# A field-attention kernel on one core: first tile's pairs in four field blocks, last tile's softmax in two parts

## Chip, cores and metric

One core of a Trainium2 chip. The time is the device time of one execution in microseconds; the median of 3 runs of the kernel before is 655.96 (655.63 to 656.03).

## What is computed

For 512 batch rows, 33 fields of 128 numbers each are gathered from tables by index. All 528 pairs of fields are multiplied element by element; each product goes through a 128x128 layer with bias and relu, a dot product with the row's `gnn` vector gives a score, and a softmax over the 528 scores weights the sum of the products. A three-layer net (512, 256, 1) follows.

```python
row, col = np.triu_indices(33, k=1)
inner = x[:, row] * x[:, col]                                   # 512 x 528 x 128
fm = relu(einsum('bpd,ad->bpa', inner, attn_W) + attn_b)
scores = einsum('ba,bpa->bp', gnn, fm)
attn_output = einsum('bp,bpd->bd', softmax(scores), inner) * 100.0
h = concatenate([gnn, attn_output, gnn], axis=1)
h = maximum(h @ W_top1 + b_top1, 0.0)
h = maximum(h @ W_top2 + b_top2, 0.0)
y = h @ W_top3
```

## The kernel before

The batch is four tiles of 128 rows. A tile's gathers (33 indirect DMAs that POOL issues, L265) put fields side by side in `rows`, batch row on the partition. TensorE transposes each field (L561), in groups of four (`XFIELDS`), and ScalarE copies a group to `emb` (L424), where the 128 numbers of a field lie on the partitions and each batch row has its 33 fields in a run, followed by a repeat of the first 16 (L431). So pair (i, i + s) for s = 1 to 16 is a shifted read of one run, and a ring of 33 x 16 shifts gives the 528 pairs.

The main loop has 128 slots, 32 a tile, each for four batch rows (k, k + 32, k + 64, k + 96) and their 2112 pair columns:

- VectorE multiplies (`products`, L294) into one of two buffers `prod`.
- TensorE multiplies the first 174 pairs of each row by the weights as they are (`direct`, L580, 2 matmuls of 348 columns in plain fp32). The other 354 are split into a high part, which ScalarE makes (`high_part`, L467), and a low part, VectorE (`low_part`, L313); three matmuls on each of three banks (`split`, L595, 472 columns) give the same product.
- ScalarE applies bias and relu (L473, L481, L485) into `fm_x` (four buffers) and `fm_y` (three).
- TensorE adds up the scores, for two slots at a time (`score`, L617): four matmuls side by side on strips of 32 output columns, one for each batch row. Their weights are a 32-column window of `diag`, which is zero but for the row's `gnn` vector, so a row's scores come out on a partition of its own.

Each engine has its instructions in an order written out by hand. TensorE's order in slot n:

```python
direct(n + 1)
if t < TILES - 1 and k in X_SLOTS: transposes(j, AUX)      # next tile's fields
if t > 0 and k in Y_SLOTS: y_multiply(t - 1, ...)          # last tile's output
split(n)
if n % 2 == 0 and n > 0: score(n // 2 - 1)
```

After a tile's last scores ScalarE copies them out in slot 1 of the next tile, VectorE takes the maximum in slot 2, ScalarE the exponentials in slot 3, VectorE scales in slot 4 (L352 to L360) and folds the wrapped half of the ring, which makes of the scores a 33 x 33 triangle `square`. SyncE stores it to DRAM (L203) and loads it back block-diagonally (`y_loads`, L219, L222): four batch rows are stacked into one 128x128 matrix `ymat`, and `y_multiply` (L628) multiplies four stacks a slot, in eight of the tile's slots (`Y_SLOTS`). VectorE multiplies by `emb` (L325) and adds up (L333).

Before the loop all 33 fields of the first tile are gathered, transposed and copied; VectorE waits for all copies, and makes the first two products in two pieces, the columns whose fields have come first (L294, 768 and 1344 elements). After the loop TensorE runs the net for the first 384 rows while the last tile's softmax, store and loads run; then it multiplies the last tile's 32 stacks (L704), VectorE works on eight stacks at a time (L399, L407), and the net for the last 128 rows follows (L658, L668, L676).

## Time and profile before

| | before |
|---|---|
| median of 3 runs | 655.96 us |
| profiled execution, its time | 655.3 us |
| its span, first to last instruction | 653.5 us |
| TensorE busy | 606.0 us (93%) |
| VectorE busy | 556.2 us (85%) |
| ScalarE busy | 515.4 us (79%) |
| POOL busy | 209.1 us (32%) |
| chain that ended last, by engine | PE 91%, POOL 4%, issue 2% |

The shares are averages over three stages: the gathers of the first tile, the loop, and the tail. Matmul records overlap, since they are pipelined; a slot's length is read from the starts of like instructions in two slots. A record "x4" merges four instructions in a row.

### The profile page before, as it was taken

To read this page: it belongs to the slowest core of one execution; us is meant where nothing else is said; L and a number is where in the kernel's file an instruction comes from. 1 tells how busy PE (TensorE), PEld (TensorE's weight loads), DVE (VectorE), ACT (ScalarE), POOL (GpSimd) and SP (SyncE) were. 2 spreads that over 40 slices of the span, in tenths; PEclk is the share of its full clock that TensorE was granted. 3 is DMA by queue.
4 is the path that set the end of the run, shared out by engine and by line. 5 is a ranking of instruction groups with operands and counts; after the bars stand their busy time and mean duration, and the time that the engine had idled before them with its cause. 6 is when DMAs were issued, how large, how long until landed. Compare 5 with 4: busy or idle time off the path is not lost.

```text
span 653.5 us, 10699 instructions
## 1 busy us (share of the span) xinstructions
PE 606.0 (93%) x4177; PEld 426.2 (65%) x4177; DVE 556.2 (85%) x340; ACT 515.4 (79%) x614; POOL 209.1 (32%) x143
## 2 busy tenths in 40 slices
PE   2229999999999999999999999999999999999995
PEld 1116676666666677677766777676766777677665
DVE  2028999899999999999999999999999999999525
ACT  2327899998889989998789989988789788878631
POOL 6765888488882667650000000000000000000200
PEclk9999999999999999999999999999999999999998
DMA  2123111311114221214000110001002800010020
GB/s 62 53 74 118 37 30 33 145 27 32 33 33 170 67 70 44 55 49 150 0 1 36 41 42 22 20 21 22 2 1 68 236 21 21 21 42 2 1 65 1
DMA packets 40467, 32.10 MB, mean 49 GB/s; under 512 B 22433, under 2 KB 35873, under 8 KB 39906
## 3 DMA queue, kind: packets, MB, share of 16 engines
q1 hardware_dynamic: 35618, 14.37, 8.7%
q0 software_dynamic: 4800, 17.05, 8.2%
q8 instruction: 34, 0.56, 0.4%
q14 instruction: 15, 0.12, 0.1%
HBM read 20.85 MB, written 10.55 MB: 48 GB/s over the span
## 4 chain that ended last, share of the span: by engine, by line
PE 91%; POOL 4%; issue 2%; DVE 1%; DMA 1%; ACT 1%; DVEq 0%
PE pp L595 38%; PE pp L580 26%; PE pp L617 19%; POOL rows L265 4%; PE pp L628 3%; PE pp L561 2%; PE pp L658 1%; PE pp L668 1%; DVE prod L399 1%; PE pp L704 1%; DVE zT L407 1%; DMA rows<-in_tbl_dram,ids_sb 0%; DMA ids_sb<-in_ids_dram 0%; PE pp L676 0%; DVE prod L294 0%
## 5 line engine op out<-in xcount | busy, mean ns | idle before, releaser
L294 DVE TENSOR_TENSOR prod<-emb 128x2112 f32<-128x2112 f32 (+2 forms) x130 | 302.0, 2324 | 48.3 <-ACT emb L424 37.6
L265 POOL DMA_INDIRECT rows<-in_tbl_dram,ids_sb x132 | 202.5, 1534 | 79.8 <-issue 36.6
L313 DVE TENSOR_TENSOR low<-prod,high 128x1416 fp32r<-128x1416 f32 x128 | 208.5, 1629 | 18.5 <-ACT high L467 17.6
L580 PE MATMUL pp<-prod,wT 128*128 128x348 f32 x512 | 181.2, 476 | 3.2 <-DVE prod L294 2.2
L467 ACT ACTIVATE high<-prod 128x1416 fp32r<-128x1416 f32 x128 | 179.5, 1403 | 1.7 <-DVE prod L294 1.7
L595 PE MATMUL pp<-high,w_hi 128*128 128x472 f32 x384 | 170.6, 444 | 0.0
L481 ACT ACTIVATE fm_y<-pp,attn_b_sb 128x944 f32<-128x944 f32 x128 | 134.1, 1048 | 41.6 <-PE pp L595 41.6
L595 PE MATMUL pp<-high,w_lo 128*128 128x472 f32 x384 | 144.8, 377 | 0.0
L595 PE MATMUL pp<-low,w_hi 128*128 128x472 f32 x384 | 144.8, 377 | 0.0
L580 PEld LDWEIGHTS pp<-prod,wT 128*128 128x128 f32 x512 | 92.4, 191 | 71.1 <-issue 41.5
L473 ACT ACTIVATE fm_x<-pp,attn_b_sb 128x696 f32<-128x696 f32 x128 | 107.9, 843 | 34.6 <-PE pp L580 34.4
L274 POOL MEMSET emb<- 128x4096 f32 x1 | 3.5, 3522 | 316.4 <-DVE zT L333 316.4
L617 PE MATMUL pp<-fm_y,diag 128*32 128x354 f32 x1024 | 99.7, 460 | 0.0
L485 ACT ACTIVATE fm_y<-pp,attn_b_sb 128x472 f32<-128x472 f32 x128 | 84.6, 661 | 0.0
L595 PEld LDWEIGHTS pp<-high,w_hi 128*128 128x128 f32 x384 | 72.5, 189 | 16.2 <-issue 1.3
L595 PEld LDWEIGHTS pp<-high,w_lo 128*128 128x128 f32 x384 | 72.7, 189 | 15.3 <-issue 0.2
L595 PEld LDWEIGHTS pp<-low,w_hi 128*128 128x128 f32 x384 | 72.3, 188 | 10.6
L617 PE MATMUL pp<-fm_x,diag 128*32 128x174 f32 x1024 | 62.8, 317 | 1.1 <-ACT fm_y L485 1.1
L424 ACT ACTIVATE emb<-pp 128x512 f32<-128x512 f32 (+1 forms) x36 | 37.0, 1029 | 28.0 <-PE pp L561 28.0
L617 PEld LDWEIGHTS pp<-fm_x,diag 128*32 128x32 f32 x1024 | 26.7, 108 | 43.7 <-issue 43.4
L561 PE MATMUL pp<-ident,rows 128*128 128x128 f32 x132 | 24.6, 313 | 30.9 <-DMA rows<-in_tbl_dram,ids_sb 30.9
L561 PEld LDWEIGHTS pp<-ident,rows 128*128 128x128 f32 x132 | 18.2, 159 | 41.3 <-DMA rows<-in_tbl_dram,ids_sb 34.5
(53 smaller groups left out, 223.8 us busy)
## 6 DMA issues: line engine op xcount, KB each, us to landing
rows_scratch<-rows POOLq DMA_DIRECT2D x4, 2048.0 KB, 6.6
yrows<-rows_scratch SPq DMA_DIRECT2D x24, 256.0 KB
rows<-in_tbl_dram,ids_sb POOLq DMA_INDIRECT x132, 3.1
square_scratch<-square SPq DMA_DIRECT2D x4, 528.0 KB, 2.7
ymat<-square_scratch SPq DMA_DIRECT2D x96, 16.0 KB
rows<-in_W_top_dram SPq DMA_DIRECT2D x1, 768.0 KB, 4.6
rows<-in_W_top_dram SPq DMA_DIRECT2D x1, 512.0 KB, 5.7
emb<-square_scratch SPq DMA_DIRECT2D x4, 128.0 KB, 3.8
```

Source lines behind the costliest of these rows:

```text
L265: pool.indirect_dma_start(out=rows[:, f, :], out_offset=None, in_=tables[f], in_offset=bass.IndirectOffsetOnAxis(ap=ids_sb[:, t, f:f + 1], ...
L294: return nc.vector.tensor_tensor(o, a, b, ALU.mult)
L313: nc.vector.tensor_tensor(low[:, s, :].rearrange("p (c g i) -> p c g i", c=YBANKS, g=QUAD), src, high[:, s, :].rearrange("p (c g i) -> p c ...
L424: nc.scalar.activation(dst, src, ACT.Copy).then_inc(s_copied, 1)
L467: nc.scalar.activation(high[:, s, :].rearrange("p (c g i) -> p c g i", c=YBANKS, g=QUAD), src, ACT.Copy).then_inc(s_high, 1)
L473: nc.scalar.activation(fm_x[:, n % 4, :].rearrange("p (c m) -> p c m", c=XBANKS), pp[:, 0:XBANKS, 0:QUAD * XB], ACT.Relu, bias=attn_b_sb[: ...
L481: nc.scalar.activation(fm_y[:, n % 3, 0:first].rearrange("p (c m) -> p c m", c=YBANKS - 1), pp[:, XBANKS:AUX - 1, 0:QUAD * YB], ACT.Relu, ...
L485: nc.scalar.activation(fm_y[:, n % 3, first:YCOLS], pp[:, AUX - 1, 0:QUAD * YB], ACT.Relu, bias=attn_b_sb[:, 0:1]).then_inc(s_reluy, 1)
L561: last = nc.tensor.transpose(pp[:, bank, c * TILE:(c + 1) * TILE], rows[:, XFIELDS * j + c, :], ident[:, :])
L580: last = nc.tensor.matmul(pp[:, c, 0:QUAD * XB].rearrange("p (g i) -> p g i", g=QUAD), wT[:, :], rhs, start=True, stop=True)
L595: last = nc.tensor.matmul(pp[:, XBANKS + c, 0:cols], w[:, :], p[:, s, c * cols:(c + 1) * cols], start=(a == 0), stop=(a == 2))
L617: last = nc.tensor.matmul(pp[32 * g:32 * g + 32, bank, 0:pairs].rearrange("p (c i) -> p c i", c=banks), diag[n // STRIP % 2][:, at:at + 32 ...
```

## The change

The first tile's 33 fields are taken as two blocks of 17, 0 to 16 and 16 to 32. Its 528 pairs become four sets: the pairs inside the first block (a ring of 17, 136 pairs), the pairs of fields 0 to 15 with 17 to 24 and with 25 to 32 (two crossed sets of 16 x 8 = 128), and the ring of the second block (136). Each set has eight slots, each slot 16 batch rows, so the first tile keeps 32 slots. `emb[0]` gets two runs of 25 for each batch row. Fields are gathered and transposed in groups of 4, 4, 4, 4, 1, 4, 4, 4, 4 (`GROUPS0`); the first product waits for the first five. The other groups are transposed in slots 2, 3, 5 and 7, their repeats made in slots 9 and 11, and the next tile's groups come from slot 10 on, where they came from slot 6 on.

```diff
+RING = FIELDS // 2 + 1
+HALVES = RING // 2
+SIDE = RING - 1
+WHOLE = Shape(QUAD, PAIRS, 87, 118)
+RINGED = Shape(4 * QUAD, RING * HALVES, 23, 30)
+CROSSED = Shape(4 * QUAD, SIDE * HALVES, 22, 28)
+GROUPS0 = ((0, 4), (4, 4), (8, 4), (12, 4), (16, 1), (17, 4), (21, 4), (25, 4), (29, 4))
+BEFORE = 5
+P_SLOTS = (2, 3, 5, 7)
+P_REPEAT_SLOTS = (9, 11)
...
+                if n >= QUADS:
+                    w, dims_a, dims_b, first = WIDE, [[0, SHIFTS], [1, FIELDS]], [[1, SHIFTS], [1, FIELDS]], 1
+                elif sh is RINGED:
+                    w, dims_a, dims_b, first = WIDE0, [[0, HALVES], [1, RING]], [[1, HALVES], [1, RING]], 1
+                    at = 0 if n < PHASE else BLOCK
+                else:
+                    w, dims_a, dims_b, first = WIDE0, [[1, SIDE], [0, HALVES]], [[0, SIDE], [1, HALVES]], \
+                        BLOCK + 1 + HALVES * (n // PHASE - 1)
...
+                if n == 0:
+                    dve.wait_ge(s_copied, 1 + BEFORE)
+                    dve.wait_ge(s_emb, REPEATS // 2)
+                elif n == PHASE:
+                    dve.wait_ge(s_copied, PRO - 2)
+                elif n == 2 * PHASE:
+                    dve.wait_ge(s_copied, PRO)
+                elif n == 3 * PHASE:
+                    dve.wait_ge(s_emb, REPEATS)
```

In all tiles a slot's four rows are now consecutive (4k to 4k + 3); `fm_x` and `fm_y` become one `fm` with four buffers, row after row, and the scores of a row are taken in two halves of 264 columns rather than in 174 and 354. In the first tile a slot of 16 rows takes four times four score matmuls of 136 or 128 columns. The weight windows of the first tile are made anew for every second slot (16 small copies on ScalarE, where four were).

```diff
+                    for r in range(0, sh.rows, QUAD):
...
+                        for c in range(sh.pairs // width):
...
+                            for g in range(QUAD):
+                                row, at = row_of(n) + r + g, n % 4 * SLOT_COLS + (r + g) * sh.pairs + c * width
+                                rhs = AP(tensor=fm, offset=at, ap=[[4 * SLOT_COLS, 128], [1, width]])
```

On TensorE, before the loop and around slot 2 of the first tile, before (the names: `rows` gathered fields, `prod` products, `fm_x`, `fm_y` relu outputs):

```order
L561 MATMUL pp<-ident,rows 128x128 x33
L580 MATMUL pp<-prod,wT 128x348 x4
...
L617 MATMUL pp<-fm_x,diag 32x174 x4
L617 MATMUL pp<-fm_y,diag 32x354 x4
L617 MATMUL pp<-fm_x,diag 32x174 x4
L617 MATMUL pp<-fm_y,diag 32x354 x4
L580 MATMUL pp<-prod,wT 128x348 x2
L595 MATMUL pp<-high,w_hi 128x472
```

and now:

```order
L731 MATMUL pp<-ident,rows 128x128 x17
L749 MATMUL pp<-prod,wT 128x368 x4
...
L795 MATMUL pp<-fm,diag 32x136 x32
L749 MATMUL pp<-prod,wT 128x368 x2
L731 MATMUL pp<-ident,rows 128x128 x4
L764 MATMUL pp<-high,w_hi 128x480
```

17 transposes stand ahead of the first direct product where 33 did, the other 16 stand in the loop, and two slots' scores are 32 instructions where they were 16.

The softmax of the first tile has two rings and two crossed sets to scale, folds the two rings, and copies them into the square. On VectorE, between two low parts in slot 4 of the second tile, before:

```order
L352 RECIPROCAL inv_total<-total 128x1
L357 TENSOR_SCALAR square<-expd,inv_total 128x16x33
L360 TENSOR_TENSOR square<-square 128x16x16
L313 TENSOR_TENSOR low<-prod,high 128x1416
L294 TENSOR_TENSOR prod<-emb 128x2112
```

and now (`gnn_sb` and `zT` serve as the rings' scratch, `ytmp` as the square):

```order
L460 RECIPROCAL inv_total<-total 128x1
L455 TENSOR_SCALAR gnn_sb<-expd,inv_total 128x8x17
L455 TENSOR_SCALAR zT<-expd,inv_total 128x8x17
L455 TENSOR_SCALAR ytmp<-expd,inv_total 128x16x8 x2
L487 TENSOR_TENSOR gnn_sb<-gnn_sb 128x8x8
L487 TENSOR_TENSOR zT<-zT 128x8x8
L490 COPY ytmp<-gnn_sb 128x16x16
L490 COPY ytmp<-zT 128x16x16
L412 TENSOR_TENSOR low<-prod,high 128x1416
L386 TENSOR_TENSOR prod<-emb 128x2112
```

Three operations became nine, ahead of the same low part. The clearing that stood in slot 2 is gone for this tile.

The last tile's scores are copied out a first time after 20 of its 32 slots (`CUT`), and the softmax of these 80 rows runs at the distances of a tile's end (slots 21 to 24). The stacks of the tile ahead move to slots 8, 10, ... 22, and the last tile's first five groups of four stacks are multiplied in slots 27 to 31. The other 48 rows have the second softmax after the loop; 12 stacks are left for the tail, in three parts of four.

```diff
+CUT = 20
+CUT_EVENTS = CUT * QUAD // YROWS
+Y_SLOTS = ((),) + ((9, 11, 15, 17, 21, 23, 27, 29),) * (TILES - 2) \
+    + (tuple(8 + 2 * j for j in range(YEVENTS)) + tuple(range(QUADS - CUT_EVENTS, QUADS)),)
+TAIL = TILE - CUT * QUAD
+TSTACKS = TAIL // STACK
+TPARTS = TAIL // YROWS
...
+            store_square(TILES - 1)
+            for j in range(CUT_EVENTS):
+                y_loads(TILES - 1, j)
+            sp.wait_ge(s_y, YEVENTS * (TILES - 1) + CUT_EVENTS)
+            store_square(TILES)
```

On SyncE's queue, from the last loads of the third tile on, before:

```order
L219 DMA yrows<-rows_scratch 128x4x128
L222 DMA ymat<-square_scratch 32x4x32 x4
L203 DMA square_scratch<-square 128x1056
L246 DMA emb<-square_scratch 32x32x32 x4
L248 DMA out_dram<-ytmp 1x512
```

and now:

```order
L284 DMA yrows<-rows_scratch 128x4x128
L287 DMA ymat<-square_scratch 32x4x32 x4
L267 DMA square_scratch<-square 4x32x1056
L284 DMA yrows<-rows_scratch 128x4x128
L287 DMA ymat<-square_scratch 32x4x32 x4
...
L267 DMA square_scratch<-square 4x32x1056
L314 DMA emb<-square_scratch 32x12x32 x4
L316 DMA out_dram<-ytmp 1x512
```

The pair of loads L284, L287 stands five times behind the first store. A second store comes behind them, and each of the last four loads brings 12 blocks where it brought 32.

## Rows read from the trace of the kernel before

**Rows 1.** Windows: busy us (x instructions) of PE, PEld, DVE, ACT, POOL; clock, DMA

```profile
48.00:150.00 102.00, 99.99 (x653) 69.50 (x654) 93.60 (x48) 91.84 (x106) 75.63 (x43) 1.00 0.20 69
```

**Rows 2.** Timeline (start us, us, engine, line): direct products, last tile's slots 26, 28, 30

```profile
588.84 1.45 PE L580 MATMUL pp<-prod,wT 128*128 128x348 f32 x4
...
597.19 1.45 PE L580 MATMUL pp<-prod,wT 128*128 128x348 f32 x4
...
606.45 0.85 PE L580 MATMUL pp<-prod,wT 128*128 128x348 f32 x2
```

**Rows 3.** Timeline: direct products either side of one transpose group, first tile

```profile
100.52 1.45 PE L580 MATMUL pp<-prod,wT 128*128 128x348 f32 x4
...
109.29 1.15 PE L580 MATMUL pp<-prod,wT 128*128 128x348 f32 x3
```

**Rows 4.** Timeline: from the gathers to the loop's first matmuls

```profile
24.74 1.12 PE L561 MATMUL pp<-ident,rows 128*128 128x128 f32 x4 [3.84 <-DMA rows<-in_tbl_dram,ids_sb]
...
46.31 0.47 PE L561 MATMUL pp<-ident,rows 128*128 128x128 f32 x1 [0.53 <-DMA rows<-in_tbl_dram,ids_sb]
...
47.25 3.03 DVE L294 TENSOR_TENSOR prod<-emb 128x1344 f32<-128x1344 f32 x2 [3.29 <-ACT emb L424]
...
48.96 2.66 PE L580 MATMUL pp<-prod,wT 128*128 128x348 f32 x4 [2.17 <-DVE prod L294]
```

**Rows 5.** Groups by shape: busy us, mean ns of one, idle before

```profile
L294 DVE TENSOR_TENSOR prod<-emb 128x2112 f32<-128x2112 f32 x126 | 297.1, 2358 | 10.7
...
L424 ACT ACTIVATE emb<-pp 128x512 f32<-128x512 f32 x32 | 35.4, 1107 | 28.0 <-PE pp L561 28.0
...
L360 DVE TENSOR_TENSOR square<-square 128x256 f32<-128x256 f32 x4 | 2.6, 641 | 0.1
```

**Rows 6.** Timeline of PE: score matmuls of one slot, and the next slot's first

```profile
337.29 0.78 PE L617 MATMUL pp<-fm_y,diag 128*32 128x354 f32 x8
...
337.89 0.48 PE L617 MATMUL pp<-fm_x,diag 128*32 128x174 f32 x8
...
338.18 0.78 PE L617 MATMUL pp<-fm_y,diag 128*32 128x354 f32 x8
```

**Rows 7.** Timeline: VectorE's softmax of the first tile, and the direct product behind

```profile
208.76 0.15 DVE L352 RECIPROCAL inv_total<-total 128x1 f32<-128x1 f32 x1
...
210.30 1.62 DVE L313 TENSOR_TENSOR low<-prod,high 128x1416 fp32r<-128x1416 f32 x1
...
212.03 2.36 DVE L294 TENSOR_TENSOR prod<-emb 128x2112 f32<-128x2112 f32 x1
...
214.46 1.43 PE L580 MATMUL pp<-prod,wT 128*128 128x348 f32 x4
...
216.03 2.36 DVE L294 TENSOR_TENSOR prod<-emb 128x2112 f32<-128x2112 f32 x1
```

**Rows 8.** Timeline of SyncE's queue after the second tile's softmax

```profile
354.74 0.34 SPq L203 DMA_DIRECT2D square_scratch<-square  x1
359.29 0.38 SPq L219 DMA_DIRECT2D yrows<-rows_scratch  x1
...
361.69 0.43 SPq L219 DMA_DIRECT2D yrows<-rows_scratch  x1
```

**Rows 9.** The page's DMA issues: KB each, median us to landing

```profile
emb<-square_scratch SPq DMA_DIRECT2D x4, 128.0 KB, 3.8
```

**Rows 10.** Timeline of the tail: 32 stacks, VectorE on them, the matmuls behind

```profile
633.92 7.31 PE L704 MATMUL pp<-emb 128*128 128x128 f32 x64
635.91 1.22 DVE L399 TENSOR_TENSOR prod<-emb,pp 128x1024 f32<-128x1024 f32 x1 [10.90 <-PE pp L704]
...
643.75 2.34 DVE L407 TENSOR_REDUCE zT<-prod 128x32 f32<-128x1024 f32 x2
...
646.14 1.96 PE L658 MATMUL pp<-zT,rows 128*128 128x128 f32 x8 [4.91 <-DVE zT L407]
```

**Rows 11.** Windows, end of the tail; the clock is the sixth figure after the span

```profile
646.10:649.00 2.90, 2.86 (x14) 2.86 (x15) 0.00 (x0) 1.47 (x4) 0.00 (x0) 0.54 0.00 0
```

More of the change, by code:

```diff
@@ L125, in field_attention_tower @@
         s_zero = sem("s_zero")
+        s_first = [sem(f"s_first{i}") for i in range(len(GROUPS0))]
         s_field = [sem(f"s_field{i}") for i in range(XEVENTS)]
@@ L148, in field_attention_tower @@
         s_band = sem("s_band")
+        s_fold0 = sem("s_fold0")
         s_square = sem("s_square")
@@ L362, in _ @@
[L362 to L369 removed]
+                if u > 0:
+                    dve.wait_ge(s_square_out, 16 * u)
+                    nc.vector.memset(wrapped, 0.0).then_inc(s_clear, 1)
@@ L370, in _ @@
+            for n in range(AHEAD):
+                product(n)
             low_part(0)
@@ L563, in transposes, with first_transposes @@
                 last.then_inc(s_xpose, 1)
-            for j in range(XEVENTS):
-                pe.wait_ge(s_field[j], 16 * group_size(j))
-                if j >= 2:
-                    pe.wait_ge(s_copied, j)
-                transposes(j, XBANKS + j % 2)
+            def first_transposes(g, bank):
+                f, n = GROUPS0[g]
+                pe.wait_ge(s_first[g], 16 * n)
+                for c in range(n):
+                    last = nc.tensor.transpose(pp[:, bank, c * TILE:(c + 1) * TILE], rows[:, f + c, :], ident[:, :])
+                last.then_inc(s_xpose, 1)
+            for g in range(BEFORE):
+                if g >= 2:
+                    pe.wait_ge(s_copied, g)
+                first_transposes(g, XBANKS + g % 2)
             pe.wait_ge(s_split_w, 3)
-            pe.wait_ge(s_copied, PRO)
+            pe.wait_ge(s_copied, 1 + BEFORE)
             def direct(n):
+                sh = shape(n)
                 pe.wait_ge(s_prod, n + 1)
@@ L609, in score @@
                 for n in (2 * m, 2 * m + 1):
-                    first, end = n % QUADS == 0, n % QUADS == QUADS - 1
-                    for bank, fm, pairs, banks, b in ((SCX, fm_x, XPAIRS, XBANKS, XB), (SCY, fm_y, YPAIRS, YBANKS, YB)):
-                        slots = 4 if bank == SCX else 3
-                        for g in range(QUAD):
-                            at = 32 + 32 * (QUAD * (n % STRIP) + g) - n % QUADS
-                            rhs = AP(tensor=fm, offset=(n % slots) * QUAD * pairs + g * b,
-                                     ap=[[slots * QUAD * pairs, 128], [QUAD * b, banks], [1, b]])
-                            last = nc.tensor.matmul(
-                                pp[32 * g:32 * g + 32, bank, 0:pairs].rearrange("p (c i) -> p c i", c=banks),
-                                diag[n // STRIP % 2][:, at:at + 32], rhs,
-                                start=first, stop=end)
+                    pe.wait_ge(s_relux, n + 1)
@@ new lines, in score @@
+                    pe.wait_ge(s_reluy, n + 1)
+                    sh, phase, width = shape(n), PHASE if n < QUADS else QUADS, min(shape(n).pairs, PAIRS // 2)
+                    for r in range(0, sh.rows, QUAD):
+                        first = r == 0 and (n % phase == 0 or n == cut)
+                        end = r == sh.rows - QUAD and (n % phase == phase - 1 or n == cut - 1)
+                        for c in range(sh.pairs // width):
+                            if n >= QUADS:
+                                bank, col = SCX + c, 0
+                            else:
+                                bank = SCY if n >= 3 * PHASE else SCX
+                                col = 0 if n // PHASE in (0, 3) else RINGED.pairs + CROSSED.pairs * (n // PHASE - 1)
+                            for g in range(QUAD):
+                                row, at = row_of(n) + r + g, n % 4 * SLOT_COLS + (r + g) * sh.pairs + c * width
+                                rhs = AP(tensor=fm, offset=at, ap=[[4 * SLOT_COLS, 128], [1, width]])
+                                window = 32 + 32 * (row % STRIP) - row // QUAD
+                                last = nc.tensor.matmul(pp[32 * g:32 * g + 32, bank, col:col + width],
+                                                        diag[strip_of(n) % 2][:, window:window + 32], rhs,
+                                                        start=first, stop=end)
```

449 lines of the change are left out of this document (269 added, 180 removed).

## Prediction

> **What bounds the kernel now.** I read the windows first. In the stretch that holds most of the first tile TensorE is busy 99.99 of 102 us, VectorE 93.60 and ScalarE 91.84 [rows 1]: TensorE sets the pace, the other two are 8 to 10% behind it. So a matmul added to the loop costs its full time, one taken out gives it back, and work added to the other two is free until their margin is gone. Then I took the pace itself, from the direct products that open every second slot: two slots take 8.35 us, and 9.26 with one group of attention-output stacks in them, so such a group costs 0.91 [rows 2]. With one group of four transposes two slots take 8.77, so that costs 0.42 [rows 3]. Last come the two places where TensorE is not the bound: before the loop, which begins at 48.96 because all 33 gathers are waited for [rows 4], and in the tail, where TensorE waits for VectorE's sums over the last tile's stacks. The change works on both.
>
> **The start.** The transposes of fields 12 to 15 begin at 24.74, that of field 32 at 46.31; 17 gathers lie between, 1.27 us each [rows 4]. Field 16 can so be transposed at about 26.0. ScalarE is then still copying the group ahead (24.74 + 1.12 of transposes + 1.11 for a copy of 512 elements [rows 4, 5], so to 26.97). The copy of field 16 writes 256 elements, half of 512; between half of 1.11 and all of it I take 0.6, so 27.6. The repeats it needs were made from fields 0 to 7 long before. A product has a fixed part of 0.15 (the reciprocal of one element [rows 7]) and (2.358 - 0.15) / 2112 = 1.045 ns an element [rows 5]: 2.42 for the 2176 of a ring slot, so 30.0. TensorE began 1.71 after VectorE's last two pieces of 1.5 [rows 4], so 0.1 to 0.2 behind: 30.1. **Gain 18.9 us.** The first two slots start with more columns at the half clock (2.66 for four direct matmuls of 348 [rows 4], 2.81 at 368), and the second product follows after 2.4 rather than 1.5: +0.3.
>
> **First tile, inside the loop.** Sixteen ring slots have 2176 columns, sixteen crossed ones 2048, and 32 x 2112 is the same sum, so split and direct work stays; the direct part's share rises from 696 to 720 columns on average, which I put at +0.3. The score matmuls go from 16 a slot (four groups of 174 and 354 columns, each group twice) to 32 of 136 or 128. Two passes of four 174-column matmuls take 338.18 - 337.89 = 0.29, two of 354 take 0.60 [rows 6]: 0.83 to 0.85 ns a column and no fixed part. Eight passes of 136 are then 0.91 and of 128 0.85, against 0.89: 0. If a pass could not be shorter than the shortest seen, 0.145, it would be 1.16 a slot, +0.27 x 32 = +8.6; I take 0, since the two shapes lie on one line through nothing, and keep 8.6. In the other tiles 264 + 264 columns replace 174 + 354 of 528: 0. Four transpose groups (16 fields) move from the wait into slots 2, 3, 5 and 7: 4 x 0.42 = **+1.7** [rows 3]. Their fields are there: the last lands by 46.3, and at 4.2 a slot these run from about 44 to 65. The next tile's gathers stand behind the same 33 and the same store on POOL, and are wanted at slot 10 (about 78) instead of slot 6 (about 79): 0. ScalarE gets four copies of 1.11 [rows 5], two repeats and 14 small diagonal copies, some 10 us, into a tile in which it idles 10 of 102, so 13 of 133: hidden, with little over.
>
> **Crossed products.** Here one operand repeats each element eight times and the other runs eight long. The nearest row for such short runs is the 256-element add that reads with a stride of 33: 0.641, of which 0.15 + 0.27 would be the plain price, so 0.87 ns more an element [rows 5]. Crossed products lie between 2.29 (plain) and 2.29 + 2048 x 0.87 = 4.07. I take 2.29, since their innermost reads are either eight neighbours or one place, as in the plain product. The Trainium skill says (SBUF — State Buffer, the cachelines) that an access which stays in a 16-byte line runs at full rate and each step to another line costs. This trace bears it out for the add; by that rule the crossed product is plain and the sum stays.
>
> **Softmax of the first tile.** VectorE now takes 1.54 for reciprocal, scale and fold [rows 7]. The change makes nine operations: 0.15, two of 136 (0.29 each), two of 128 (0.29), two folds of 64 (0.28 with the stride's price), two copies of 256 (0.42), together 2.7 with one clearing less: +1.0. Behind this place VectorE runs without a gap, 216.03 - 212.03 = 4.00 a slot, and the direct product at 214.46 begins 0.07 after its product's end [rows 7]. No margin: **+1.0**.
>
> **Last tile.** Twenty slots' scores get a softmax of their own, and five groups of stacks move from the tail into slots 27 to 31: 5 x 0.91 = **+4.6** [rows 2]. The scores' copy, maximum, exponential and scale stand at the same distances behind slot 20 as now behind a tile's end, where they cost TensorE next to nothing. They take VectorE's margin once more, and TensorE's margin over it grows only slowly: +0.2. SyncE needs 4.55 for the store and 2.40 for the five loads of a group [rows 8], and landing takes up to 3.8 (the larger loads of the tail [rows 9]): 10.75. From the scale's end (210.3) to slot 27's place is 4.2 to the direct product at 214.46 and 8.35 less a split of 2.1 more, 10.4: up to 0.35 late, nothing if the loads land sooner; +0.2. The other four are further apart.
>
> **The tail.** The stacks start behind the early layers at 633.92 as now. Today 8 stacks are followed by VectorE after 1.99, eight operations of 1.22 follow, and TensorE resumes at 646.14, 12.2 later [rows 10]. With 12 stacks in three parts of four it is 1.05, then six operations of 512 elements at 0.69 and a join of 0.1: 5.2. **Gain 7.0.** The layers behind run now at a clock of 0.54 from 646.1 to 649 (so mostly at 1.2 GHz, after 4.9 us without a matmul) [rows 11]. TensorE will idle half as long; at 2.4 GHz the 2.86 busy there would be 1.5. Between 0 and 1.3 I take a gain of 0.8.
>
> **Sum:** -18.9 + 0.3 + 0.3 + 1.7 + 1.0 + 4.6 + 0.2 + 0.2 - 7.0 - 0.8 = -18.4. The profiled execution took 655.3 (span 653.5), 0.1% under the median of 655.96; the sum is made against its rows and taken from the median: **637.6** (span 635.1). The terms' own bounds, without the score passes, give 635.0 to 640.
>
> **Rivals.**
> Short matmuls: every pass of four costs at least 0.145 whatever its width, 637.6 + 8.6 = 646.2. For it: no pass shorter than 174 columns is in the trace, and each now carries as many weight loads for fewer columns. Against: the two shapes show no fixed part. The Trainium skill (TensorE: Matmul & The Clock Gate, back-to-back issue gap) gives some 81 ns for a matmul of 128 columns with its weight load in a stream. By that the 32 of a slot would be 2.6 us and the tile over 50 us longer; the rows have four side by side in 145 ns, 36 each, so it does not hold for four column strips. 12 in 100.
> ScalarE becomes the bound of the first tile: of its 10 us added, four copies fall into slots 2 to 7, and if the spare time of only 4 us lies where the work does, +6: 643.6. Against: while it copies for the next tile today, TensorE stays at 99.99 of 102 [rows 1]. 10 in 100.
> The cut gains less: each of the five groups' loads comes some 0.6 late: +3, 640.6. 8 in 100.
> Slower than before: the crossed products at the add's rate, 4.07. VectorE's crossed slot is then 4.00 - 0.07 - 0.07 + 1.78 = 5.6 against TensorE's 4.1, and 16 such slots cost 24: 661.6. It decides once VectorE's slot is 18.4 / 16 = 1.15 above TensorE's, at some 3.7 us a product. 5 in 100.
> The early start does not come about, since something else (a clearing, a repeat) holds the first product back for fields past 16, and only the tail gains: about 654. 2 in 100.
> The forecast itself has 63 in 100.
>
> **Range and chances.** The range reaches from 635.0 to 646.3 and holds the forecast, the cut that gains less, ScalarE's case and the short matmuls. About 0.2%, 1.3 us, can be told from no change here. Faster 0.94 (all cases but the last two, and part of the last), same 0.01, slower 0.05.
>
> **What would show it.** In the profile of the changed kernel the first direct product should begin at 30.1 and the 4.2 us pace hold from the third slot on. Score passes of 136 columns should start 0.115 apart; 0.145 is the first rival. Crossed products should last 2.3, ring products 2.4. VectorE should hold TensorE up by about 1 us once after the first softmax. From the stacks' first matmul to the layers behind should be 5.2, with the clock near 1.0 there. A first direct product after 33, a crossed product over 3, or five stack groups that wait in slots 27 to 31 would make it wrong.

## The result: 7.4 of the forecast 18.4 us, and the profile after

The changed kernel takes **648.59 us** (median of 4 runs, 648.29 to 650.14), the kernel before on the same chip 656.00 (655.63 to 656.86). The ratio is 0.988 with a 95% interval of 0.987 to 0.990. It is faster, by 7.4 us; 18.4 were forecast, and the time lies above the range of 635.0 to 646.3.

The early start came as forecast. Timeline of the changed kernel, from the first product on (L386 is the product, L749 the direct matmul, L764 the split one):

```profile
27.62 4.76 DVE L386 TENSOR_TENSOR prod<-emb 128x2176 f32<-128x2176 f32 x2 [19.49 <-ACT emb L557]
...
30.20 2.79 PE L749 MATMUL pp<-prod,wT 128*128 128x368 f32 x4 [3.71 <-DVE prod L386]
...
34.07 2.79 PE L749 MATMUL pp<-prod,wT 128*128 128x368 f32 x4 [1.08 <-ACT fm L619]
...
36.12 1.15 PE L764 MATMUL pp<-high,w_hi 128*128 128x480 f32 x1
```

The first product begins at 27.62 (27.6 forecast), the first direct matmul at 30.20 (30.1; before at 48.96 [rows 4]). The first window shows the pace as before [rows 1], TensorE full and ScalarE at 97.36 of 102, so it is not the bound:

```profile
48.00:150.00 102.00, 102.00 (x1091) 80.70 (x1082) 91.98 (x47) 97.36 (x123) 71.93 (x42) 1.00 0.20 68
```

Groups by shape on VectorE, ring slots first, then crossed ones (compare [rows 5]):

```profile
L386 DVE TENSOR_TENSOR prod<-emb 128x2176 f32<-128x2176 f32 x16 | 38.7, 2426 | 21.0 <-ACT emb L557 19.5
L386 DVE TENSOR_TENSOR prod<-emb 128x2048 f32<-128x2048 f32 x16 | 36.7, 2293 | 1.7
```

Score matmuls of two slots and what follows them, timeline of PE (compare [rows 6]):

```profile
65.17 2.06 PE L795 MATMUL pp<-fm,diag 128*32 128x136 f32 x64
67.17 1.45 PE L749 MATMUL pp<-prod,wT 128*128 128x352 f32 x4
...
99.69 1.96 PE L795 MATMUL pp<-fm,diag 128*32 128x128 f32 x64
101.57 1.45 PE L749 MATMUL pp<-prod,wT 128*128 128x352 f32 x4
```

64 of them take 2.00 and 1.88, so a pass of four takes 0.125 and 0.118, near the forecast's 0.115 and under the 0.145 of the first rival.

To see where the rest went I took the first split matmul of five slots and the end of the span as marks, and the time between them, in us:

| kernel | slot 0 at | slots 0 to 2 | to slot 32 | to slot 96 | to slot 127 | to the end | span |
|---|---|---|---|---|---|---|---|
| before | 54.59 | 7.05 | 128.70 | 288.66 | 136.69 | 37.80 | 653.5 |
| changed | 36.12 | 8.69 | 130.16 | 288.26 | 147.11 | 36.53 | 646.9 |
| difference | -18.47 | +1.64 | +1.46 | -0.40 | +10.42 | -1.27 | -6.6 |

The last tile lost 10.4 where 5.0 were forecast, and the tail gained 1.3 where 7.8 were. The queue of SyncE shows why. Its timeline, the store (L267) and the first load behind it (L284, in the tail L314), for the second tile, the last tile's first part and its second part:

```profile
339.25 0.54 SPq L267 DMA_DIRECT2D square_scratch<-square  x1
349.63 0.38 SPq L284 DMA_DIRECT2D yrows<-rows_scratch  x1
...
574.84 0.52 SPq L267 DMA_DIRECT2D square_scratch<-square  x1
585.22 0.39 SPq L284 DMA_DIRECT2D yrows<-rows_scratch  x1
...
618.76 0.52 SPq L267 DMA_DIRECT2D square_scratch<-square  x1
629.14 1.85 SPq L314 DMA_DIRECT2D emb<-square_scratch  x4
```

These three stores hold the queue for 10.38 each. Before it was 4.55 for the second tile [rows 8], and 2.75 in the tail and for the first tile. Timeline of SyncE's queue in the tail before the change:

```profile
625.04 0.34 SPq L203 DMA_DIRECT2D square_scratch<-square  x1
627.79 2.69 SPq L246 DMA_DIRECT2D emb<-square_scratch  x4
```

The bytes are the same, 528 KB. TensorE meets the delay in slot 123 (L805 are the stacks in the loop) and in the tail (L881), timeline of PE:

```profile
584.09 1.45 PE L749 MATMUL pp<-prod,wT 128*128 128x348 f32 x4
...
589.01 2.04 PE L805 MATMUL pp<-ymat,yrows 128*128 128x128 f32 x8 [3.47 <-DMA ymat<-square_scratch]
...
593.31 1.34 PE L749 MATMUL pp<-prod,wT 128*128 128x348 f32 x4
...
626.67 1.16 PE L838 MATMUL pp<-gT,rows 128*128 128x128 f32 x8
632.74 4.55 PE L881 MATMUL pp<-emb 128*128 128x128 f32 x24 [4.91 <-issue]
639.58 1.89 PE L838 MATMUL pp<-zT,rows 128*128 128x128 f32 x8 [2.30 <-DVE zT L535]
```

The wait of 4.91 has "issue" beside it. No semaphore event is attached to it, but the four loads were issued from 629.14 to 630.5, 10.4 after the store, and landed some 2 us later, just ahead of 632.74. The page's chain that ended last names the store outright, at 3% of the span (two pieces, 10.39 and 10.36 us):

```profile
PE 82%; issue 5%; DMA 5%; DVE 4%; POOL 2%; ACT 1%; SPq 1%; DVEq 0%; ACTq 0%
PE pp L764 33%; PE pp L749 23%; PE pp L795 17%; PE pp L805 4%; DMA square_scratch<-square 3%; POOL rows L329 2%; DVE low L412 2%; PE pp L723 2%; PE pp L838 1%; PE pp L848 1%; DMA ymat<-square_scratch 1%; DVE prod L386 1%; PE pp L881 1%; ACT
```

The change orders a slot's rows consecutively, so the partition p = 32g + k holds batch row 4k + g, and the store puts it there: its destination is 4 x 32 x 1056 words, where it was 128 x 1056. That stood in the rows of SyncE's queue under the change. The theory tested first is that this form takes 10.4 us because of its outermost dimension of four (A). The rival is that the store is slow for where its rows go in DRAM, four rows apart (B), or that the tail and slot 123 wait for something else that the cut brought (C). The recorded expectations below name them differently: in experiment 1 their Theory B is C, in experiment 3 their A2 is B, and in experiment 2 their Theory B is a fourth, that the store is slow through the transfers beside it.

### The profile page after: what moved, and what is told of

Read it like the earlier page. It is cut to its first block, busy times and chain, and to the rows that moved or that the text cites. A ratio compares the mean times of both kernels' runs of the same rounds, so it can differ in the third digit from the quotient of the medians.

```text
span 646.9 us, 11731 instructions
## 1 busy us (share of the span) xinstructions
PE 608.1 (94%) x4689; PEld 440.5 (68%) x4689; DVE 559.7 (87%) x359; ACT 518.5 (80%) x626; POOL 230.5 (36%) x143
## 4 chain that ended last, share of the span: by engine, by line
PE 82%; issue 5%; DMA 5%; DVE 4%; POOL 2%; ACT 1%; SPq 1%; DVEq 0%; ACTq 0%
PE pp L764 33%; PE pp L749 23%; PE pp L795 17%; PE pp L805 4%; DMA square_scratch<-square 3%; POOL rows L329 2%; DVE low L412 2%; PE pp L723 2%; PE pp L838 1%; PE pp L848 1%; DMA ymat<-square_scratch 1%; DVE prod L386 1%; PE pp L881 1%; ACT fm L619 1%; PE pp L731 0%
## 5 line engine op out<-in xcount | busy, mean ns | idle before, releaser
L619 ACT ACTIVATE fm<-pp,attn_b_sb 128x944 f32<-128x944 f32 (+8 forms) x384 | 310.9, 853 | 81.6 <-PE pp L764 45.5
L386 DVE TENSOR_TENSOR prod<-emb 128x2112 f32<-128x2112 f32 (+2 forms) x128 | 301.7, 2358 | 30.3 <-ACT emb L557 19.5
L412 DVE TENSOR_TENSOR low<-prod,high 128x1416 fp32r<-128x1416 f32 (+2 forms) x128 | 207.7, 1623 | 21.9 <-ACT high L611 20.4
L749 PE MATMUL pp<-prod,wT 128*128 128x348 f32 (+2 forms) x512 | 183.2, 480 | 4.9 <-DVE prod L386 3.7
L611 ACT ACTIVATE high<-prod 128x1416 fp32r<-128x1416 f32 (+2 forms) x128 | 178.4, 1394 | 2.6 <-DVE prod L386 2.6
L764 PE MATMUL pp<-high,w_hi 128*128 128x472 f32 (+2 forms) x384 | 168.9, 440 | 0.0
L764 PE MATMUL pp<-high,w_lo 128*128 128x472 f32 (+2 forms) x384 | 144.6, 376 | 0.0
L764 PE MATMUL pp<-low,w_hi 128*128 128x472 f32 (+2 forms) x384 | 144.2, 376 | 0.0
L749 PEld LDWEIGHTS pp<-prod,wT 128*128 128x128 f32 x512 | 92.2, 191 | 61.4 <-issue 30.4
L795 PE MATMUL pp<-fm,diag 128*32 128x264 f32 (+2 forms) x2560 | 127.8, 344 | 0.1
L795 PEld LDWEIGHTS pp<-fm,diag 128*32 128x32 f32 x2560 | 72.8, 109 | 47.6 <-issue 17.1
L764 PEld LDWEIGHTS pp<-high,w_hi 128*128 128x128 f32 x384 | 73.0, 190 | 14.8 <-issue 0.8
L764 PEld LDWEIGHTS pp<-high,w_lo 128*128 128x128 f32 x384 | 72.8, 190 | 14.4 <-issue 0.3
L764 PEld LDWEIGHTS pp<-low,w_hi 128*128 128x128 f32 x384 | 72.6, 189 | 10.0
L805 PEld LDWEIGHTS pp<-ymat,yrows 128*128 128x128 f32 x232 | 30.9, 195 | 11.3 <-issue 5.6
L805 PE MATMUL pp<-ymat,yrows 128*128 128x128 f32 x232 | 31.7, 281 | 4.1 <-DMA ymat<-square_scratch 4.1
```

Of the source, the lines that this page charges most:

```text
L386: return nc.vector.tensor_tensor(o, a, b, ALU.mult)
L412: nc.vector.tensor_tensor(low[:, s, 0:YBANKS * sh.ycols].rearrange("p (c g i) -> p c g i", c=YBANKS, g=sh.rows), split_pairs(n), high[:, s ...
L611: nc.scalar.activation(high[:, s, 0:YBANKS * sh.ycols].rearrange("p (c g i) -> p c g i", c=YBANKS, g=sh.rows), split_pairs(n), ACT.Copy).t ...
L619: return nc.scalar.activation(dst, src, ACT.Relu, bias=attn_b_sb[:, 0:1])
L749: last = nc.tensor.matmul(pp[:, c, 0:sh.xcols].rearrange("p (g i) -> p g i", g=sh.rows), wT[:, :], rhs, start=True, stop=True)
L764: last = nc.tensor.matmul(pp[:, XBANKS + c, 0:cols], w[:, :], p[:, s, c * cols:(c + 1) * cols], start=(a == 0), stop=(a == 2))
```

## Experiments

All times are medians, and each ratio is against the kernel before on the same chip: 657.07 for experiments 1 to 3 and the fill before the loop, 656.47 for the 8 x 16 store, the late start, the cut at 16 and the 16 fills in the tail, 656.83 for the 16 x 8 store and the 8 fills in the tail. Where runs of different groups are compared, their times may differ by a few tenths for that alone.

### 1. The store flat, its loads permuted

```diff
-                dst = AP(tensor=square_dram, offset=t * TILE * SQUARE + first,
-                         ap=[[SQUARE, QUAD], [QUAD * SQUARE, 32], [1, n]])
+                dst = AP(tensor=square_dram, offset=t * TILE * SQUARE + first, ap=[[SQUARE, 128], [1, n]])
...
-                return AP(tensor=square_dram, offset=row * SQUARE + first,
-                          ap=[[lane, LOWER], [STACK * SQUARE, n], [1, LOWER]])
+                t, r, k = row // TILE, row % STACK, row % TILE // STACK
+                return AP(tensor=square_dram, offset=(t * TILE + 32 * r + k) * SQUARE + first,
+                          ap=[[lane, LOWER], [SQUARE, n], [1, LOWER]])
```

> The changed kernel, but the squares are stored in the order of their partitions (128 rows in one dimension, as before the change), and the loads pick the rows from there. Theory A (the store with an outer dimension of 4 runs on few DMA engines, 10.4 us where 2.7 did): SyncE goes from the store to the first loads 2.7 to 4.6 us later instead of 10.4, slot 27 of the last tile no longer waits (its split came 10.8 after the one before, it should be 6.1), the tail's stacks start right behind the early layers, 5 us sooner; about 638 us, 10 to 11 under the changed kernel's 648.6. Theory B (the loads of the cut come late because SyncE's queue or the small loads are slow, whatever the store): store shorter, but the time stays within 2 us of 648.6. The output is the reference's.

634.98 (634.18 to 635.52), ratio 0.966 (0.964 to 0.968), span 633.5: 13.6 us less than the changed kernel, and 3 less than the 638 expected. Of the 13.4 between the two profiled executions 5.8 lie in the last tile, 6.7 in the tail, and 0.7 in slots 0 to 2, which the store does not touch. SyncE's queue in the tail, and TensorE's row there:

```profile
612.10 0.34 SPq L266 DMA_DIRECT2D square_scratch<-square  x1
614.81 1.84 SPq L314 DMA_DIRECT2D emb<-square_scratch  x4
```

```profile
620.02 1.16 PE L838 MATMUL pp<-gT,rows 128*128 128x128 f32 x8
621.01 2.84 PE L881 MATMUL pp<-emb 128*128 128x128 f32 x24
626.21 1.13 PE L838 MATMUL pp<-zT,rows 128*128 128x128 f32 x8 [2.36 <-DVE zT L535]
```

The store holds the queue for 2.71, the stacks start behind the early layers, and the layers follow the stacks' start by 5.20, which is the forecast's figure. C falls: the cut is still there, and with the store flat slot 123 has no wait.

### 2. The slow store put into the kernel before

```diff
-                sp.dma_start(square_dram[t][:, FIELDS:SQUARE], square[:, FIELDS:SQUARE]).then_inc(s_square_out, 16)
+                dst = AP(tensor=square_dram, offset=t * TILE * SQUARE + FIELDS,
+                         ap=[[SQUARE, QUAD], [QUAD * SQUARE, 32], [1, SQUARE - FIELDS]])
+                sp.dma_start(dst, square[:, FIELDS:SQUARE]).then_inc(s_square_out, 16)
```

> The kernel before, with one statement changed: the store of a square has the changed kernel's form (4 x 32 rows, each group's rows four apart). The loads read the same places as before, so the weights of the batch rows are mixed up; nothing else is left out. Theory A: each store takes 10.4 us instead of 2.7 to 4.6. In the three inner tiles this is hidden (first stacks only in slot 9), in the tail the stacks start at about 640.5 instead of 633.9: 661 to 663 us against 656. Theory B (the store is slow in the changed kernel only through what runs beside it, such as the loop's other transfers): store 2.7 and 656.

666.05 (665.13 to 666.31), ratio 1.013 (1.012 to 1.015). Timeline of the tail, SyncE and then TensorE:

```profile
625.63 0.59 SPq L205 DMA_DIRECT2D square_scratch<-square  x1
635.81 2.32 SPq L248 DMA_DIRECT2D emb<-square_scratch  x4
```

```profile
633.52 1.16 PE L660 MATMUL pp<-gT,rows 128*128 128x128 f32 x8
641.34 10.15 PE L706 MATMUL pp<-emb 128*128 128x128 f32 x64 [6.66 <-issue]
```

The loads' addresses stay as they were, so they fetch the rows in the wrong order and the kernel's output is wrong; the work is the same. The store's form brings 10.2 in another kernel too, in the tail where nothing of the loop runs beside it, so the fourth theory falls. The tail's stacks start 7.4 later than at 633.92 [rows 10] (0.6 of it had come earlier). They also last 10.15 where they lasted 7.31: the granted clock, behind a wait of 6.66, is 0.71 in their window (641.3 to 651.5) where it was 1.00. That is 2.8 more, and most of what lies between the 661 to 663 expected and 666. Inside the loop nothing moved (136.66 for the last tile, 136.69 before): the kernel before has its loads far enough ahead there.

### 3. The same rows of DRAM, in four stores of 32 rows

```diff
+                src = square0 if u == 0 else square[:, FIELDS:SQUARE]
+                for g in range(QUAD):
+                    dst = AP(tensor=square_dram, offset=(t * TILE + g) * SQUARE + first,
+                             ap=[[QUAD * SQUARE, 32], [1, n]])
+                    sp.dma_start(dst, src[32 * g:32 * g + 32, :]).then_inc(s_square_out, 16)
```

> The changed kernel with each store cut into four DMAs of 32 rows; the same rows go to the same scattered places. Theory A1 (what counts is that the outermost dimension has only 4 entries): the four together take 3 to 5 us until the first loads, the time is 638 to 641. Theory A2 (what counts is that neighbouring partitions write rows four apart in DRAM): 10 us as before, 648.6.

635.05 (634.30 to 635.39), ratio 0.966 (0.964 to 0.968), the same as the flat store, and 3 below the expected 638 to 641. Timeline of SyncE's queue in the tail:

```profile
611.96 1.71 SPq L269 DMA_DIRECT2D square_scratch<-square  x4
615.48 1.85 SPq L316 DMA_DIRECT2D emb<-square_scratch  x4
```

From the first of the four stores to the first load it takes 3.52. The words go exactly where the changed kernel puts them, so B falls.

### 4. How the time depends on the outermost dimension

In the flat store 64 unused words stand behind every 16 rows (or every 8), so that its destination has 8 blocks of 16 rows (16 of 8). The 16 x 8 form, without the load addresses that follow it:

```diff
-                dst = AP(tensor=square_dram, offset=t * TILE * SQUARE + first, ap=[[SQUARE, 128], [1, n]])
+                dst = AP(tensor=square_dram, offset=t * (TILE + 16) * SQUARE + first,
+                         ap=[[8 * SQUARE + 64, 16], [SQUARE, 8], [1, n]])
```

> The flat store, with 64 unused words behind every 16 rows, so that its destination is 8 blocks of 16 rows of 4224 bytes. If the outermost dimension of the destination decides over how many DMA engines the rows are spread (4 blocks took 10.4 us from issue to the first load, 128 rows took 2.7), 8 blocks take about half of 10.4, 5.2; the time stays within 0.7 of 635.0, since the fifth load group had 4.5 us to lose with the slow store and about 1 with this one, and the tail has 3.5 us in hand. If only the jumps between rows in DRAM counted, a block of 16 neighbouring rows would be as fast as 128 rows: 2.7. If any second dimension cost the same, 10.4 and about 648.

> The flat store once more, now as 16 blocks of 8 rows with 64 unused words between them (the tail's four loads become eight, since their rows cross a block's end). Issue to first load was 10.4 us with 4 blocks, 6.2 with 8 and 2.7 with 128 rows. If the number of outermost blocks sets how many DMA engines take the store, 16 blocks use all of them and it is back at 2.7 to 3.2; the time is then 635.0 to 636 (four more issues of about 0.45 in front of the tail, inside its 3.5 us in hand). If a block costs by itself for being nested, it stays above 4 and the time near the 636.9 of 8 blocks.

636.91 (636.26 to 637.54) and 635.35 (634.93 to 635.89); ratios 0.970 (0.969 to 0.972) and 0.967 (0.966 to 0.969). The tail's store in five kernels, by SyncE's queue and by a window inside the transfer:

| destination | kernel | issue to first load | DMA share | GB/s |
|---|---|---|---|---|
| 4 x 32 rows | changed | 10.38 | 0.21 | 61 |
| 4 x 32 rows | experiment 2 | 10.18 | 0.21 | 63 |
| 8 x 16 rows | experiment 4 | 6.13 | 0.44 | 117 |
| 16 x 8 rows | experiment 4 | 3.79 | 0.88 | 236 |
| 128 rows | experiment 1 | 2.71 | 0.90 | 373 |

The windows behind the last two columns (their last two figures), of the changed kernel:

```profile
620.00:628.60 8.60, 7.80 (x29) 3.93 (x27) 0.00 (x0) 2.22 (x4) 0.00 (x0) 1.00 0.21 61
```

of 8 x 16:

```profile
614.10:618.60 4.50, 4.50 (x16) 2.65 (x15) 0.00 (x0) 0.58 (x1) 0.00 (x0) 1.00 0.44 117
```

of 16 x 8:

```profile
613.15:615.35 2.20, 2.20 (x8) 1.29 (x7) 0.00 (x0) 0.58 (x1) 0.00 (x0) 1.00 0.88 236
```

and of the flat store:

```profile
612.95:614.40 1.45, 1.45 (x6) 0.90 (x5) 0.00 (x0) 0.58 (x1) 0.00 (x0) 1.00 0.90 373
```

The share is the mean over 16 DMA engines: 0.21, 0.44 and 0.88 are 3.4, 7.0 and 14.1 engines at work on average, for 4, 8 and 16 blocks. The Trainium skill states the rule (DMA: Bandwidth & Descriptors, Why a DMA increments its semaphore by 16 and not by 1): a DMA runs on the largest number of engines, up to 16, that divides the slowest dimension on both of its sides. By that rule the source's 128 partitions and the destination's 4 blocks give 4 engines, and these rows agree: the averages are 84 to 88% of 4, 8 and 16. The number of engines is not all: it is 3.79 for 16 blocks against 2.71 for 128 rows, with nearly the same share (0.88, 0.90) and 236 GB/s against 373. So the expectation of 2.7 to 3.2 for 16 blocks was missed too, though its time of 635 to 636 came. Why is not settled; the 64 unused words behind each block, which the flat store has not, were not tested alone. The expectation for 8 blocks was 5.2 and a time within 0.7 of 635.0; both were missed, since slot 123 waits 0.6 and the tail 0.5 with a store of 6.1. So by an estimate, 6.13 less the wait of 0.64 in slot 123, a store may hold the queue for some 5.5 us here before it costs anything.

### 5. The early start taken back

```diff
-BEFORE = 5
+BEFORE = 9
-P_SLOTS = (2, 3, 5, 7)
+P_SLOTS = ()
```

> The flat store, and the first product waits for all nine groups of fields as the kernel before did; block sets, the cut and the rest stay. If the start's gain is the wait alone (first direct product 30.1 against 48.96): the first product starts 20 us later (47.5), the four transpose groups leave the loop (-1.7) and the first two slots lose their slow ramp by 0 to 1, so 635.0 + 20.1 - 1.7 - 0.5 = 652.9, between 652 and 654; what is left against the kernel before is then the cut, -3.1 (4.8 in the last tile, -7.9 in the tail), and -0.4. If the block form had a price of its own in the first tile that the early start hid, the time is 655 or more; if it has a gain of its own, under 651.

655.06 (653.88 to 655.54), ratio 0.998 (0.997 to 0.999). That is 20.1 above the flat store and not 17.9. The two profiled executions lie only 18.9 apart, since the late start's was one of its faster ones (654.26); the other 1.2 lies between executions and chips. For the 18.9 the marks say which part I had wrong:

| kernel | slot 0 at | slots 0 to 2 | to slot 32 | to slot 96 | to slot 127 | to the end | span |
|---|---|---|---|---|---|---|---|
| flat store (1) | 35.99 | 7.98 | 130.16 | 288.25 | 141.31 | 29.85 | 633.5 |
| late start (5) | 56.70 | 7.33 | 129.10 | 288.25 | 141.33 | 29.76 | 652.5 |
| cut at 16 (6) | 35.99 | 8.76 | 130.16 | 288.27 | 140.27 | 30.77 | 634.2 |
| fill before the loop (7) | 33.92 | 8.33 | 130.19 | 288.24 | 141.35 | 29.74 | 631.8 |
| fill of 8 in the tail too (8) | 33.68 | 8.52 | 130.11 | 288.24 | 141.33 | 28.50 | 630.4 |

Timeline of the late start, its first product and first direct matmul:

```profile
48.21 4.76 DVE L386 TENSOR_TENSOR prod<-emb 128x2176 f32<-128x2176 f32 x2 [40.07 <-ACT emb L557]
...
50.78 2.79 PE L749 MATMUL pp<-prod,wT 128*128 128x368 f32 x4 [3.83 <-DVE prod L386]
```

The kernel before reached slot 0 at 54.59, this one at 56.70, 2.1 later. About 1.0 lies ahead of the product (48.21, before 47.25 [rows 4]): behind the last gather this kernel transposes and copies a group of four fields, where the kernel before did one field. About 0.9 lies in the product: the kernel before makes its first two products in two pieces and only the second waits for the last fields, this one makes whole products (direct matmul at 50.78, before 48.96). The last 0.3 lies between the direct matmuls and slot 0's split. The split of the 2.1 is read from these rows and not tested. So the kernel is 1.4 faster than the kernel before and not 3.6. The block form has no price of its own in the loop beyond 0.7 (slots 0 to 32 take 136.43, before 135.75; the forecast's two terms of 0.3 cover it). What is left is the last tile's change, 4.6 more in the last tile and 8.0 less in the tail. The four transpose groups are the difference between the first two rows in slots 0 to 32: 138.14 - 136.43 = 1.71, forecast 1.7.

### 6. The cut after 16 slots

```diff
-CUT = 20
+CUT = 16
```

> The flat store with the last tile cut after 16 slots instead of 20: four groups of stacks in the loop and 16 stacks in four parts in the tail. By the prediction's terms the loop gets 0.9 back and the tail has one part more, two operations of 0.69 on VectorE, +1.4: 635.5. If the tail's end hangs on the second store and its loads instead, the larger loads add 0.5 to that: 636. If a group in the loop costs more than the 0.91 that the pairs of slots show, it is faster than 635.0.

635.26 (634.47 to 636.05), ratio 0.967 (0.966 to 0.969). In the marks a group out of the loop gives 1.04 back and costs 0.92 in the tail, with 0.8 more in slots 0 to 2, which have the same code in both kernels (the part on why the prediction was wrong says where they come from). The cut's place makes no difference that can be told between 16 and 20.

### 7. and 8. TensorE kept busy in its two waits

The start showed another cost: the first four direct matmuls take 2.79 (before 2.66 [rows 4]), nearly twice the 1.5 of later ones. So eight matmuls of 128 columns whose result nobody reads were put ahead of the first direct product; then also 16, and 8, behind the tail's stacks.

```diff
+            for i in range(FILL):
+                nc.tensor.matmul(pp[:, AUX, 0:128], wn[:, :], ident[:, :], start=True, stop=True)
...
+            for i in range(TAIL_FILL):
+                nc.tensor.matmul(pp[:, SCY, 128:256], wn[:, :], ident[:, :], start=True, stop=True)
```

> As e1_flat_store, with eight matmuls of 128 columns in plain fp32 on constant tiles, into a PSUM bank nobody reads, between the transposes of field 16 and the first direct product, where TensorE idles from 26.5 to 30.2 in the changed kernel. In that kernel the slots 0 and 1 took 8.7 us where they took 7.1 before, since its records stay at half clock until about 39. Theory: TensorE's clock rises sooner when it is not idle there, and slots 0 and 1 take 1 to 2 us less; 636 to 637. Rival: the products and relus set the pace of the first two slots, and the clock does not matter: the same as e1_flat_store within 0.5 us.

> The kernel with the flat store and eight filler matmuls ahead of the loop (633.6), and 16 more 128-column matmuls of the same kind behind the last stacks, where TensorE waits 2.4 us for the sums over them. If the clock of the last layers falls because of that wait, the filler keeps it up and the 5.9 us from the layers' first matmul to the end become 5.0: 632.7, between 632.2 and 633.2. If the clock falls anyway, or the layers there wait for ScalarE more than for TensorE, no change: 633.6, or up to 0.3 more where the filler ends after the sums.

> The kernel before with 16 filler matmuls in the tail (633.25) had its last layers begin at 625.49, right behind the filler, where the sums had come 5.20 after the stacks' start at 619.23, so at 624.4; behind that it took 5.9 to the end, against 7.25 without filler. With 8 fillers (1.8 us less) TensorE waits some 0.7 for the sums instead. If the clock stays up over that, the end comes 1.0 sooner: 632.2, between 631.9 and 632.6. If the clock falls in the shorter wait too, the layers take up to 7.25 again: 633.5.

633.62 (633.59 to 633.71), then 633.25 (633.19 to 633.36) with 16 in the tail and **632.20** (632.16 to 632.33) with 8; ratios 0.964 (0.963 to 0.966), 0.965 (0.963 to 0.966) and 0.963 (0.961 to 0.964). Ahead of the loop, timeline of PE with the fill:

```profile
26.13 3.62 PE L740 MATMUL pp<-ident,wn 128*128 128x128 f32 x16
30.06 1.72 PE L752 MATMUL pp<-prod,wT 128*128 128x368 f32 x4 [0.31 <-DVE prod L387]
```

The direct part takes 1.72 instead of 2.79, and slot 0's split comes 2.1 sooner; 1.7 are left at slot 2. Against the flat store it is 1.4 less, as its theory said (1 to 2); the 636 to 637 beside it started from the 638 that experiment 1 had been expected to take. In the tail the layers behind the wait need 7.33 from their first matmul to the end with the flat store (626.21 to 633.54), as before the change (7.35, 646.14 to 653.49). Their windows with the flat store show the clock at 0.84 and 0.61, in part at 1.2 GHz:

```profile
626.20:628.50 2.30, 2.24 (x15) 2.06 (x16) 0.00 (x0) 1.14 (x4) 0.00 (x0) 0.84 0.00 0
628.50:632.00 3.50, 3.13 (x15) 2.20 (x14) 0.00 (x0) 1.00 (x3) 0.00 (x0) 0.61 0.00 0
```

With 8 fills the wait is 0.57 instead of 2.36, the clock stays at 2.4 GHz, and the same work takes 5.98 (624.41 to 630.39):

```profile
621.89 1.95 PE L890 MATMUL pp<-ident,wn 128*128 128x128 f32 x16
624.41 1.13 PE L842 MATMUL pp<-zT,rows 128*128 128x128 f32 x8 [0.57 <-DVE zT L537]
```

```profile
624.00:630.00 6.00, 3.82 (x28) 3.00 (x28) 0.26 (x1) 2.03 (x7) 0.00 (x0) 1.00 0.00 0
```

With the fill ahead of the loop alone that work took 7.21 (624.55 to 631.76). Sixteen fills kept the clock at 1.00 too (5.90 from 625.49 to the end), but ended 1.1 after the sums had come, which took most of the gain back: the stretch behind slot 127 is 29.48, against 29.74 without fill and 28.50 with 8, and the ratio cannot be told from 0.964. The expectation for 16 had the layers at 5.9 without fill; that was misread, the 7.21 is right, and the 633.25 lies just above its range. In the expectation for 8, "the kernel before" is the one with 16 fills, and its 632.2 came.

## Why the prediction was wrong, step by step

The step that failed is the one on SyncE: "SyncE needs 4.55 for the store and 2.40 for the five loads of a group", and its counterpart in the tail, "The stacks start behind the early layers at 633.92 as now". Both took the store's time from the kernel before, [rows 8], although the store's form had changed. It measured 10.38 for 4.55 and for 2.75. So the term "+0.2" for the late loads of the last tile's first group was 4.5 us in slot 123: 3.5 of waiting, and about 1.0 since the granted clock was 0.51 behind the wait (588.9 to 592.0). The stores cost 1.3 more, for which the sum had nothing. Of it 0.9 lie in slot 104, which holds the first stacks of the third tile, whose store is slow too (483.27, first load at 493.68), and 0.4 in the rest of slot 123's work, still at the lower clock. And the tail's -7.0 and -0.8 shrank to -1.3: stacks 5.1 later behind slot 127, and 1.6 more for the same stacks since they ran at a lower clock. With that one form mended the kernel takes 635.0, 2.6 below the forecast and on the edge of the range. The rival "the cut gains less" had the right place (the loads late) and a price of 0.6 a group; it left the store at its old time, and the tail it did not touch at all. The 4.55 was the slowest of the kernel before's stores (2.75 for the first tile and in the tail), so the row that was picked leaned the safe way; it is the form that makes the 10.38. The two order rows of the change showed 128x1056 turned into 4x32x1056, and the Trainium skill's rule of experiment 4 (DMA: Bandwidth & Descriptors, the same section) was there to be weighed against it. By that rule, an estimate from the page, four engines in place of sixteen take four times as long over the same packets, 10.8 for experiment 1's 2.71; 10.38 was measured.

The other terms, against experiment 1, where the store does not hide them:

| term | forecast | measured |
|---|---|---|
| early start | -18.9 | -18.6 |
| first two slots, direct share, four transpose groups | +2.3 | +2.4 |
| softmax of the first tile | +1.0 | +0.2 where it stands; second and third tile whole -0.4 |
| five stack groups, second softmax, first group's loads late | +5.0 | +4.6 |
| tail: sums in three parts | -7.0 | -7.0; and -0.9 that no term had |
| tail: clock | -0.8 | 0 |
| sum, the softmax as -0.4 | -18.4 | -20.0 |

**Softmax of the first tile.** The nine operations were right and their sum was not: from the reciprocal to the next low part it is 195.08 - 193.19 = 1.89 in the changed kernel against 1.54 [rows 7]. Timeline of DVE:

```profile
193.19 0.16 DVE L460 RECIPROCAL inv_total<-total 128x1 f32<-128x1 f32 x1
193.38 0.35 DVE L455 TENSOR_SCALAR gnn_sb<-expd,inv_total 128x136 f32<-128x136 f32 x1
193.59 0.34 DVE L455 TENSOR_SCALAR zT<-expd,inv_total 128x136 f32<-128x136 f32 x1
...
195.08 1.63 DVE L412 TENSOR_TENSOR low<-prod,high 128x1416 fp32r<-128x1416 f32 x1
```

I added whole durations, but a small operation starts 0.2 after the one ahead, though its own record lasts 0.35. So VectorE was held up for 0.35 more, and 0.16 of it reached TensorE: the first split matmuls of slots 37 and 38 lie 3.98 apart, before 3.82. The second and third tile together lost nothing (288.26 against 288.66).

**Tail.** From the stacks' start to the layers it is 5.20 against 12.22 [rows 10], the 7.0 of the forecast. The other 0.9 was luck: behind slot 127 the kernel before waited 1.12 for ScalarE's relu ahead of its last score matmuls, and this one does not wait there. Timeline of PE before the change:

```profile
619.02 0.50 PE L617 MATMUL pp<-fm_x,diag 128*32 128x174 f32 x8 [1.12 <-ACT fm_y L485]
```

**Tail's clock.** The clock was low behind a wait of 2.36 as it had been behind one of 4.91 [rows 10, 11], so halving the wait gave nothing there. Only the fill of experiment 8 brought 1.2 (7.21 to 5.98), near the 1.3 that I had put at the top of that term. Where exactly the wait gets short enough I did not try.

**The rivals.** Short matmuls do not cost more (0.118 to 0.125 a pass), crossed products run at 2.29 and not at the add's rate, and ScalarE held TensorE only once in the first tile, for 1.08 in slot 1 (34.07), as it had for 1.02 before the change. The early start did come about.

**Slots 0 to 2.** They took between 7.76 and 8.76 in kernels with the same code there. The records of the split matmuls show where the microsecond goes. Timeline of PE in the changed kernel:

```profile
38.66 0.54 PE L764 MATMUL pp<-low,w_hi 128*128 128x480 f32 x1
39.04 0.38 PE L764 MATMUL pp<-high,w_hi 128*128 128x480 f32 x1
```

Those ahead of 38.66 last 0.60, those from 39.04 on 0.38. This step comes at 39.0 in the changed kernel (8.69 for the two slots), at 39.6 with the cut at 16 (8.76), at 37.3 with the flat store (7.98) and at 36.9 with the store of 16 x 8 (7.76). So each execution leaves the slow start at another moment. Why is not explained. A difference under 1 us between single executions, where it lies in these slots, is no evidence.

## What to carry to other kernels

When a change permutes rows, look at the access pattern of each DMA that it touches. A store whose outermost dimension fell from 128 to 4 took nearly four times its old time in the tail here (10.38 against 2.75), though the bytes are the same and the same addresses in four stores of 32 rows cost nothing. Permute the reader's side, or keep the outermost dimension at 16 or 128, the two sizes that had nearly all engines at work here; by the Trainium skill's rule (DMA: Bandwidth & Descriptors, the section named in experiment 4) it is a multiple of 16 that counts and not just 16 or more, which no run here tested. A duration may be taken over from the trace of before only if shape and form are the same, so compare the forms in the order of the queue first, and price the queue from the issue of the first transfer to the landing of the last. A short wait ahead of a dependent matmul chain was worth filling with unread matmuls here (1.7 us at slot 2, 1.2 in the tail), as long as they ended before what is waited for.

## What was not expected of the hardware

- The same 528 KB take 10.4, 6.1, 3.8 and 2.7 us as 4, 8, 16 and 128 outermost rows. Scattered destinations alone cost nothing that reached the time (635.05 against 634.98).
- TensorE's first matmuls after the gathers last 2.79 for four, where later ones take 1.45 to 1.55. The windows' granted clock reads 1.00 there, but the trace of the changed kernel has no record of the clock before 39.0, just where the split matmuls' records fall from 0.60 to 0.38. So ahead of the first record that column says nothing here, and only the durations show the slower start.
- A crossed operand, one side repeating an element eight times and the other eight long, costs VectorE no more than a plain one (2293 ns for 2048 elements against 2426 for 2176).
